# Transformer block on eight cores: the sums of the fourth down pair move from GpSimd to VectorE, and the start of the first sequence is ordered anew

**Trace summary.** One profiled execution on the slowest core, in us unless ns is written; L12 is line 12 of the kernel. 1 busy time (PEld: TensorE's weight loads), 2 busy tenths in 40 slices (PEclk: granted clock), 3 DMA queues, 4 the chain that ended last, 5 costly groups with the idle time before them and its releaser, 6 DMA issues.

```text
span 2569.4 us, 36525 instructions; the slowest of 8 cores (2546.8 to 2569.4 us)
## 1 busy us (share of the span) xinstructions
PE 2464.4 (96%) x11689; PEld 1129.0 (44%) x11689; DVE 1482.8 (58%) x1794; ACT 778.1 (30%) x1164; POOL 645.5 (25%) x1164
## 2 busy tenths in 40 slices
PE   4798999979999999999999999999999999999999
PEld 2354444434444444444444444444444444444444
DVE  4635654346734366766754357767773436676675
ACT  3442242313224324124414323214522432401320
POOL 1882635232311012223311011223330101101110
PEclk9899999989999999999999999999999999999999
DMA  9887789776553554577573355568665356455544
GB/s 230 196 201 161 229 246 252 194 195 236 176 165 75 138 201 161 187 242 253 176 232 89 90 155 204 167 213 291 180 207 157 71 131 213 155 166 212 208 153 164
DMA packets 219257, 473.43 MB, mean 184 GB/s; under 512 B 138816, under 2 KB 147520, under 8 KB 196928
## 3 DMA queue, kind: packets, MB, share of 16 engines
q1 hardware_dynamic: 188096, 369.64, 46.5%
q10 hardware_dynamic: 15120, 76.55, 8.9%
q0 software_dynamic: 15856, 24.91, 7.2%
HBM read 392.43 MB, written 71.57 MB: 181 GB/s over the span
## 4 chain that ended last, share of the span: by engine, by line
PE 88%; DVE 4%; DMA 3%; issue 2%; ACT 2%; POOL 1%; ACTq 0%; DVEq 0%; POOLq 0%; SPq 0%
PE psP L774 24%; PE psS L774 18%; PE psP L873 11%; PE psS L873 10%; PE psP L726 8%; PE psS L694 4%; PE psP L733 4%; PE psP L705 3%; PE psP L902 2%; PE psS L902 1%; DMA acc<-w_out 1%; PE psS L705 1%; DVE tmp L1056 1%; DMA wr<-scr_dn 1%; DVE mx L1012 1%
## 5 line engine op out<-in xcount | busy, mean ns | idle before, releaser
L1056 DVE SCALAR_TENSOR_TENSOR tmp<-psP,tmp 128x1024 f32<-128x1024 f32 x288 | 352.7, 1225 | 358.7 <-PE psP L774 333.1
L774 PE MATMUL psS<-xs,wr 128*128 128x512 bf16 x2304 | 528.6, 379 | 5.4 <-ACT h L1239 5.4
L774 PE MATMUL psP<-xn,wr 128*128 128x512 bf16 x1536 | 367.9, 383 | 21.3 <-DMA wr<-scr_gu 13.9
L647 POOL TENSOR_TENSOR h<-tmp,sil 128x512 bf16<-128x512 f32 x96 | 111.0, 1156 | 1095.7 <-ACT sil L1274 1095.7
L1056 DVE SCALAR_TENSOR_TENSOR tmp<-psS,tmp 128x1024 f32<-128x1024 f32 x288 | 351.0, 1219 | 47.7 <-PE psS L774 45.0
L774 PE MATMUL psP<-xs,wr 128*128 128x512 bf16 x1536 | 364.0, 380 | 2.0 <-DVE xs L945 1.5
L774 PEld LDWEIGHTS psS<-xs,wr 128*128 128x128 bf16 x2304 | 225.2, 98 | 277.9 <-issue 6.8
L774 PEld LDWEIGHTS psP<-xn,wr 128*128 128x128 bf16 x1536 | 150.8, 98 | 205.9 <-issue 28.3
L774 PEld LDWEIGHTS psP<-xs,wr 128*128 128x128 bf16 x1536 | 150.7, 98 | 185.4 <-issue 6.1
L726 PE MATMUL psP<-xn,h 128*128 128x512 bf16 x1024 | 228.5, 382 | 2.3 <-ACT xn L1222 2.3
L1012 DVE TENSOR_REDUCE mx<-psS 128x1 f32<-128x128 f32 (+7 forms) x64 | 82.6, 1290 | 250.1 <-PE psS L696 250.1
(11 more groups left out here) (135 smaller groups left out, 2633.2 us busy)
## 6 DMA issues: line engine op xcount, KB each, us to landing
wr<-scr_gu SPq DMA_DIRECT2D x96, 1024.0 KB, 6.2
wr<-scr_dn SPq DMA_DIRECT2D x98, 896.0 KB, 4.9
wr<-scr_gu SPq DMA_DIRECT2D x96, 768.0 KB, 5.6
acc<-x_t ACTq DMA_DIRECT2D x32, 1024.0 KB, 11.8
out<-acc SPq DMA_DIRECT2D x30, 1024.0 KB, 8.3
xst<-x_in ACTq DMA_DIRECT2D x50, 512.0 KB, 5.6
h<-scr_qkv ACTq DMA_DIRECT2D x9, 1024.0 KB, 12.7
xs<-w_gu POOLq DMA_DIRECT2D x30, 256.0 KB, 7.7
```

The costliest lines, as they stand in the source:

```text
L647: g.tensor_tensor(hpart(0, j), t3[:, 512:1024], sil[:, 0:512], ALU.mult).then_inc(*ev("hp", s, hf, j, C11))
L774: m = t.matmul(ps[:, mat * 512:(mat + 1) * 512], wr[:, w0: w0 + 128], mov, start=(start and dc == 0), stop=(dc == 3), skip_group_check=not ...
L1056: v.scalar_tensor_tensor(dst, ps, sign * DEQ, other, ALU.mult, op).then_inc(*ev("chain", s, hf, j, key))
```

**Timings so far.**

| | before |
|---|---|
| median of 3 runs | 2589.91 us (2589.02 to 2590.94) |
| profiled execution, its own time | 2570.95 us |
| span of its slowest core (5), fastest (7) | 2569.4 us, 2546.8 us |
| granted TensorE clock, core 5 and core 7 | 0.990, 0.993 |
| PE busy, DVE, ACT, POOL | 96%, 58%, 30%, 25% |
| PE busy in 0 to 20, 20 to 40, 40 to 60, 60 to 80 us | 2.02, 10.16, 15.31, 15.45 us |
| PE busy in 100 to 120 us | 10.72 us |
| PE busy in 500 to 520, 520 to 540, 540 to 560 us | 15.03, 11.04, 13.88 us (clock 0.91, 0.74, 0.83) |
| share of DMA in 460 to 480, 500 to 520 us | 0.17, 1.32 |

**Task.**

```python
xn = layernorm(x)                                     # x: 32 x 2048 x 1024, float32
q, k, v = split(xn @ w_qkv.T)                         # inner dimension 512, one head
attn = softmax(causal(q @ k.T / sqrt(512)))
a = (attn @ v) @ w_out.T + b_out
g, u, d = w_gate / 127, w_up / 127, w_down / 127      # int32 weights, hidden 3072
return x + a + (silu(xn @ g.T) * (xn @ u.T)) @ d.T
```

**Patch.** Pair 3 of the plain down projection is treated like pairs 0 to 2: VectorE makes its sums from the ring while the pair is multiplied. The second cast of its weights and GpSimd's five sums go away, and the `x_t` loads and bias additions of that half stand where they stand in all other halves (load at quad 3, bias at quads 6 to 9). At the start, K's weights are loaded only after row tile 3 has landed, the row tiles are loaded in another order, the groups of tiles are (2, 2, 4, 3, 5) instead of (2, 3, 4, 4, 3), statistics of tiles 4 to 7 stand between VectorE's copies of the keys, group 3 is finished ahead of the first scores, and of the last group VectorE makes only the first guess and GpSimd the Newton steps, ahead of its seventh sum. The stores of the cast `w_qkv` follow the stores of the fourth to sixth gate/up piece.

```diff
-FROM_RING = (0, 1, 2)
-DN_PREP = {21: ((3, 0),), 22: ((3, 1),), 23: ((3, 2),), 24: ((3, 3),), 25: ((3, 4),)}
-GROUPS = ((0, 2), (2, 5), (5, 9), (9, 13), (13, 16))
+GROUPS = ((0, 2), (2, 4), (4, 8), (8, 11), (11, 16))
+FIRST_ROWS = {0: (), 1: (4, 5), 2: (6,), 3: (7, 8, 9, 10)}
...
-        o += [("B", 0), ("B", 1), ("G", 0), ("L", 0), ("L", 1), ("T", 0), ("B", 2), ("B", 3), ("B", 4), ("G", 1)]
-        o += [("L", 2), ("T", 1), ("L", 3), ("T", 2), ("L", 4), ("T", 3)]
-    o += [("K", 0, eb) for eb in range(4)] + [("Q", 0, eb) for eb in range(4)]
-    if s == 0:
-        o += [("B", 5), ("B", 6), ("B", 7), ("B", 8), ("G", 2), ("L", 5), ("T", 4)]
-    ahead = {0: [("B", 9), ("B", 10)], 1: [("B", 11), ("B", 12)], 2: [("G", 3)], 4: [("B", 13), ("B", 14)], 5: [("B", 15)], 6: [("G", 4)]}
+        o += [("B", 0), ("B", 1), ("G", 0), ("L", 0), ("L", 1), ("T", 0), ("B", 2), ("B", 3), ("G", 1)]
+        o += [("L", 2), ("T", 1), ("L", 3), ("T", 2), ("T", 3)]
+        o += [("K", 0, 0), ("B", 4), ("K", 0, 1), ("B", 5), ("K", 0, 2), ("B", 6), ("K", 0, 3), ("B", 7), ("G", 2)]
+        o += [("Q", 0, 0), ("Q", 0, 1), ("Q", 0, 2), ("L", 4), ("Q", 0, 3), ("T", 4), ("L", 5), ("B", 8), ("B", 9), ("B", 10), ("G", 3)]
+    else:
+        o += [("K", 0, eb) for eb in range(4)] + [("Q", 0, eb) for eb in range(4)]
+    ahead = {1: [("B", 11), ("B", 12)], 2: [("B", 13)], 3: [("B", 14)], 4: [("B", 15), ("G", 4)]}
...
 (sync_prog: stores)
-                    for p in (0, 2, 1):
-                        q.wait_ge(*at(f"WQ{p}", 0))
-                        q.dma_start(out=scr_qkv[p], ...)
                     for idx in range(GU_FIRST):
                         gu_store(idx)
+                        if idx in (3, 4, 5):
+                            p = (0, 2, 1)[idx - 3]
+                            q.wait_ge(*at(f"WQ{p}", 0))
+                            q.dma_start(out=scr_qkv[p], ...)
...
 (gpsimd_prog)
-            qkv_first(0)
...
+            def newton(s, a, b):
+                ve, y, pr = stf(2, a, b), stf(3, a, b), stf(4, a, b)
+                for k in range(3):
+                    ... y*y; *ve; *-0.5 + 1.5; y*= (four operations, each waited for)
+                g.tensor_tensor(stf(5, a, b), stf(0, a, b), y, ALU.mult).then_inc(*ev("ln", s, b - 1))
...
+            g.wait_ge(*at("LX3", 0, 3))
+            qkv_first(0)
             g.wait_ge(*at("WQ0", 0))
             qkv_first(2)
             g.wait_ge(*at("WQ2", 0))
             qkv_first(1)
...
             for idx in range(GU_FIRST):
+                if idx == 6:
+                    g.wait_ge(*at("nw", 4, "y"))
+                    newton(0, *GROUPS[4])
...
-            def cast_dn(o): ...
-                            for o, k in DN_PREP.get(u, ()):
-                                add_dn(g, o, k)
-                        if s == 0 and u == 20:
-                            cast_dn(3)
...
 (vector_prog, rstd_group)
+                if n == 4:
+                    ... per tile: -mean, var + EPS, then shift, then MAGIC minus it (20 operations on 128x1)
+                    return
...
 (vector_prog, down_plain: for all n, r == 0)
-                        if n in FROM_RING and r == 0:
+                        if r == 0:
                             ...
                                 add_dn(v, n, k)
...
 (scalar_prog)
-                            if s == 0 and hf == 1 and j == 9:
-                                dn_stored(a)
-                                for C in (C21, C22, C12, C11):
-                                    load_acc(s, hf, C)
-                            if j == 3 and s > 0:
+                            if j == 3 and (s > 0 or hf == 1):
...
-                            if 6 <= j < 10 and s > 0:
+                            if 6 <= j < 10 and (s > 0 or hf == 1):
                                 add_bias(s, hf, j - 6)
-                            if s == 0 and hf == 1 and j >= 10:
-                                for C in ((C21, C22), (C12, C11))[j - 10]:
-                                    add_bias(s, hf, C)
```

More of the change, by code:

```diff
@@ L56 @@
 GU_FIRST = 18
-FROM_RING = (0, 1, 2)
-DN_PREP = {21: ((3, 0),), 22: ((3, 1),), 23: ((3, 2),), 24: ((3, 3),), 25: ((3, 4),)}
-DN_LAST = (("DS0", 3, 4), ("DS1", 3, 1), ("DS2", 3, 2), ("DS3", 3, 3))
 MAGIC = float(0x5F3759DF)
-GROUPS = ((0, 2), (2, 5), (5, 9), (9, 13), (13, 16))
+GROUPS = ((0, 2), (2, 4), (4, 8), (8, 11), (11, 16))
+FIRST_ROWS = {0: (), 1: (4, 5), 2: (6,), 3: (7, 8, 9, 10)}
 FIRST_DMA_T = 14
@@ L233, in build_program @@
                  "max", "nm", "ex", "rec", "bn", "pv", "gs", "nw", "gn", "ln0", "ln", "nrm", "stat", "xsum", "cp", "chain", "hm", "sil", "hp", "tsum",
-                 "add", "accb", "gp", "dp", "dr", "BL"]
-        for base, n in (("LX", 8), ("LR", 2), ("XT", 2), ("WQ", 3), ("WS", 3), ("WL", 3), ("RW", 3), ("GS", 3), ("RD", 1), ("DS", 4), ("DR", 2),
+                 "add", "accb", "gp", "dr", "BL"]
+        for base, n in (("LX", 8), ("LR", 2), ("XT", 2), ("WQ", 3), ("WS", 3), ("WL", 3), ("RW", 3), ("GS", 3), ("DS", 4), ("DR", 2),
                         ("WA", 2), ("WB", 2), ("NA", 2), ("NB", 2), ("XL", 4), ("OS", 4), ("PT", 2), ("AT", 2)):
@@ L323, in quarters_dn @@
         def quarters_dn(o):
-            if o in FROM_RING:
-                return [plain_w(o, k // 2)[:, (k % 2) * 1792:(k % 2 + 1) * 1792] for k in range(4)]
-            return [accb[:, k * 1792:(k + 1) * 1792] for k in range(4)]
+            return [plain_w(o, k // 2)[:, (k % 2) * 1792:(k % 2 + 1) * 1792] for k in range(4)]
         def sum_dn(o, k):
[L330 to L333, removed]
+            n = (5 * o + k) % 4
+            return tmpb[:, n * 2048: n * 2048 + 1792]
         def sem_dn(o, k):
-            return f"DS{(5 * FROM_RING.index(o) + k) % 4 if o in FROM_RING else k % 4}"
+            return f"DS{(5 * o + k) % 4}"
         def add_dn(e, o, k):
@@ L341, in add_dn @@
             a, b, op = ((a11, a12, ALU.add), (a21, a22, ALU.add), (a11, a22, ALU.add), (a21, a11, ALU.subtract), (a12, a22, ALU.subtract))[k]
-            e.tensor_tensor(sum_dn(o, k), a, b, op).then_inc(*ev("dr" if o in FROM_RING else "dp", o, k))
+            e.tensor_tensor(sum_dn(o, k), a, b, op).then_inc(*ev("dr", o, k))
         def row_ready(e, s, ti):
@@ L350, in ring_sums_stored @@
         def ring_sums_stored(e):
-            for g in range(5 * len(FROM_RING) - 4, 5 * len(FROM_RING)):
-                e.wait_ge(*at(f"DS{g % 4}", FROM_RING[g // 5], g % 5))
+            for n in range(16, 20):
+                e.wait_ge(*at(f"DS{n % 4}", n // 5, n % 5))
         def ring_stored(e, o):
@@ L364, in dn_stored @@
                 e.wait_ge(*at(f"DR{n}", 3))
-            for n in range(4):
-                e.wait_ge(*at(*DN_LAST[n]))
+            ring_sums_stored(e)
         def dma_t(s, i):
@@ L401, in unit_done @@
                     q.wait_ge(*at("dn", 0, 0, u - NQ, part, 1))
-                    if u - NQ in FROM_RING:
-                        ring_stored(q, u - NQ)
+                    ring_stored(q, u - NQ)
                 else:
@@ L425, in dn_store_raw @@
                 for n, k in ((0, 0), (1, 2)):
[L426 to L429, removed]
+                    q.wait_ge(*at(f"N{'AB'[n]}{slot_of(0, NQ + o)}", o))
                     q.dma_start(out=scr_dn[5 + n][:, o * 1792:(o + 1) * 1792], in_=quarters_dn(o)[k]).then_inc(*ev(f"DR{n}", o, by=16))
             def dn_store(o, k):
-                q.wait_ge(*at("dr" if o in FROM_RING else "dp", o, k))
+                q.wait_ge(*at("dr", o, k))
                 q.dma_start(out=scr_dn[k][:, o * 1792:(o + 1) * 1792], in_=sum_dn(o, k)).then_inc(*ev(sem_dn(o, k), o, k, by=16))
@@ L448, in sync_prog @@
                 if s == 0:
-                    for p in (0, 2, 1):
-                        q.wait_ge(*at(f"WQ{p}", 0))
-                        q.dma_start(out=scr_qkv[p], in_=h[:, 6144 + p * 4096: 6144 + (p + 1) * 4096]).then_inc(*ev(f"WS{p}", by=16))
                     for idx in range(GU_FIRST):
                         gu_store(idx)
+                        if idx in (3, 4, 5):
+                            p = (0, 2, 1)[idx - 3]
+                            q.wait_ge(*at(f"WQ{p}", 0))
+                            q.dma_start(out=scr_qkv[p], in_=h[:, 6144 + p * 4096: 6144 + (p + 1) * 4096]).then_inc(*ev(f"WS{p}", by=16))
                         if idx == GU_FIRST - 4:
@@ L476, in sync_prog @@
                     nxt, nxt2, past, past2 = (unit_at(s, u, by) for by in (1, 2, -1, -2))
-                    if plain(s, u) and u - NQ in FROM_RING:
+                    if plain(s, u):
                         dn_store_raw(u - NQ)
@@ L496, in sync_prog @@
                             store(s, 0, C)
[L497 to L501, removed]
                     if not plain(s, u) and j == NQ + 4:
@@ L556, in rstd_start @@
                 g.tensor_scalar(stf(2, ti), stf(2, ti), EPS, None, ALU.add).then_inc(*ev("pv", s, ti))
+            def newton(s, a, b):
+                ve, y, pr = stf(2, a, b), stf(3, a, b), stf(4, a, b)
```

(51 more changed lines are left out.)

**After the run.** New time over old: 0.9853, so faster.

The changed kernel takes 2550.77 us (median), against 2589.47 us for the kernel before, run beside it: a ratio of 0.9853, 95% interval 0.9828 to 0.9878, so 38.7 us less. The profiled execution took 2551.21 us against 2570.95 us, which is only 19.7 us less. The 19.0 us between these two gains are half of what has to be explained.

What follows compares the result with a forecast made beforehand. TensorE was taken to bound the kernel, so only its waits pay. 20 us (second half of sequence 0) + 1 + 7 (start) = 28, less 3 for the `x_t` load, gave 2565 us, range 2552 to 2581 us.

Steps and rivals of the forecast that it cites:

- the down sums: Second half of sequence 0: waits behind the second cast, slow restarts and the wait ahead of the down projection go, about 20 us.
- the start: K begins at 26 us, not 31.86, counted as 1 us; the last group's Newton steps on GpSimd net about 7 us.
- a load that cost none: The 4 MB `x_t` load, now at quad 3 close behind the output stores: 3 us taken off the gain.
- 15.1 us of waits: Second half of sequence 0: TensorE's 6.1 us behind GpSimd and 9.0 us for weights in the cast's window both go.
- slow restarts: After such waits eight matmuls take 3.57 us instead of 1.9; two restarts add about 4 us.
- the late bias: Bias moved to quads 6 to 9 removes the 3.0 us wait ahead of the down projection.
- The 4.9 us wait: Second half of sequence 0: the other 4.9 us for weights stay, caused by output stores before the cast begins.
- The five sums on VectorE: VectorE's five extra sums fit into the plain stage, as pairs 0 to 2 do the same without a TensorE wait.
- two waits of 14 us in all behind VectorE: At the start: TensorE's 11.4 us wait, caused by the last group's Newton steps, and the other 2.6 us go.
- GpSimd's late refinement: GpSimd refines the last group only after its sixth sum, taken to cost 7 us at tile 11.
- The time before is 2590 us: Base of the predicted 2565 us, after a 28 us gain less 3 us; the prediction does not state it.

Runs made afterwards that it cites:

- the first comparison: The whole change against the kernel before, run beside it: 2550.77 us against 2589.47 us (medians), ratio 0.9853.

**Why the prediction was wrong in size: it had the down sums right, the start wrong, and left out the clock.**

Forecast were 2565 us, 25 us less; measured were 2550.8 us, 38.7 us less, just under the low end of 2552 us. The direction was right. About 20 us of the gain are shown to come from the down sums; the other 19 us are not in the traces of the profiled executions, and for them the runs point to the clock at the start, by counts and not by a direct test. That the forecast missed its range by only 1.2 us is luck: 8 us were counted for a start that brought none where the clock stayed up, 3 us were taken off for a load that cost none, and 19 us stood in no term.

**The main cause of the gain is that the second cast of pair 3's weights is gone, and with it the late x_t load and bias that it forced: about 20 us.** With only this part of the change the kernel took 2555.1 us against 2576.1 us on one chip and 2548.4 us against 2569.3 us on another. With the cast put back as bare transfers, nothing summed, and x_t and bias late as before, it took 2574.8 us, as much as the kernel before. Late x_t and bias alone lengthened the stage concerned, from the second half of sequence 0 to the next keys, by 3.7 us in the mean of the cores (240.6 to 244.3 us); the cast's transfers then brought it to 254.0 us, and what the kernel before has besides, GpSimd's standing and its five sums, to 259.2 us (264.1 us in the kernel with the new start alone, whose second half is the old one, on the chip of the bare transfers). The longest such stage of any core was 244.8 us with neither, 250.5 us with late x_t and bias, 270.0 us with the transfers as well, and 267.1 us in the kernel before. So on the slowest cores, which set the time, the transfers alone cost as much as everything (the stages are from profiled executions, not all on one chip): on the slowest core of the run with bare transfers the weights came 7.2 and 13.2 us late with a DMA share of 1.21 and 1.06.

Point by point:

- *The cast and GpSimd's sums cost 15.1 us of waits and 4 us of slow restarts, the late bias 3 us; about 20 us in all.* Right in size: the stage fell from 259.2 to 240.0 us in the traces of the whole change. The 4.9 us wait that was laid to the output stores stayed, at 5.0 us; no run tests its cause. The parts were split too neatly: the waits for weights and for GpSimd trade against each other, since a core whose weights come later waits less for GpSimd, and without GpSimd's part the slowest core was just as slow.
- *The five sums on VectorE fit into the plain stage.* Right: no wait of TensorE between the plain stage and the second half, which begins at 473.2 us, before at 473.0 us.
- *3 us off for the x_t load at quad 3.* This term cost nothing: no new wait for weights beside it; only 2.7 to 5.5 us for the first down weights on five of eight cores, where the kernel before had 0.7 to 5.5 us on five.
- *The new start brings 8 us, since two waits of 14 us in all behind VectorE go and GpSimd's late refinement costs 7 us at tile 11.* This step failed. The keys began 5 us earlier and the two waits went, which were 14.0 us on the slowest core but 9.6 us in the mean of the cores; but TensorE waited 14.8 to 22.5 us at tile 11 and not 7, 18.6 us in the mean: the first quad began at 211.0 us, before at 210.6 us. What I had not counted is that the freed attention comes to tile 11 earlier: TensorE was ready for it at 90.7 us on the slowest core, before at 101.5 us, while GpSimd's sixth sum ended at 105.3 us, before at 103.1 us, and the Newton steps only at 111.7 us. Nor did the one other place that was tried help. With the refinement ahead of the fifth sum the attention ended 15 us earlier and TensorE then waited 19 to 22 us for operand sums, which wait for GpSimd's eighteenth gate/up sum to be stored; the kernel took 2556.5 us. That sum ended at 212.6 us in the mean there and at 204.8 us in the changed kernel, so the first 210 us have two bounds that are late within a few us of each other, and the change touched one. With the new start alone the kernel measured 1.001 and 1.0017 times the time before on two chips, on neither of which the low clock of the next point was seen.
- *The time before is 2590 us, so 25 us less is 2565 us.* This step failed too. The profiled execution of the kernel before took 2570.95 us, and I took no notice that the timed ones took 19 us more. On one chip, 7 of 8 executions of a kernel with the old start, the new down sums and late x_t and bias had cores with a mean clock near 0.98, and in the profiled one such cores stayed at a granted clock of 0.81 from about 60 to 220 us. So had 8 of 12 executions of the kernel before there; these took 2582 to 2598 us, the four without a median of 2567 us. None of 8 executions of the whole change had such a core, 5 of them on that same chip. That is 18 us in the median of the kernel before (2585.0 us with all executions, 2567.0 us without such cores), and of the size of the 19 us that the traces do not show. The kernel with the old start and late x_t and bias and the changed one differ in these 160 us only by the start, so the counts point to the new start as what keeps the clock up. They are counts of executions on one chip, and the new start alone was never run on it, so this is not shown outright; that the first comparison ran in this state is inferred from its times, since no clocks of those executions of the kernel before are at hand. Which part of the start does it (the loads, the statistics ahead of the queries, or the long wait at tile 11) stays open. The trace speaks against the wait: the low level was there from 61 us on, and on one core it came back after a wait of 14.1 us. Nor is the clock the only thing that the old start adds: one core of that execution reached its first quad as late as 225.2 us by waits of 6.2 and 15.3 us behind VectorE's Newton steps, which the new start does not have.

One reading of the profile held well. The operation of VectorE with two inputs in SBUF on 128x3 elements took 6.25 us beside GpSimd's sums, and 0.16 us where no sum ran (the same line at 120.78 us); in the changed kernel the last group's operations on 128x1, with one input each, took 0.15 us beside such a sum. The timeline of the changed kernel on its slowest core, GpSimd's sum first:

```profile
84.82 1.14 POOL L531 TENSOR_TENSOR xs<-xs 128x512 bf16<-128x512 bf16 x1
...
85.45 0.15 DVE L932 TENSOR_SCALAR st<-mv 128x1 f32<-128x1 f32 x1
...
85.59 0.15 DVE L932 TENSOR_SCALAR st<-mv 128x1 f32<-128x1 f32 x1
```

And of the kernel before, the first and the last of GpSimd's five operations beside the slow one, which ran from 107.05 to 113.30 us:

```profile
107.69 1.17 POOL L542 TENSOR_TENSOR xs<-xs 128x512 bf16<-128x512 bf16 x1
...
112.14 1.14 POOL L547 TENSOR_TENSOR xs<-xs 128x512 bf16<-128x512 bf16 x1
```

The Trainium skill (SBUF — State Buffer, "SBUF: two separate sides") says that GpSimd and VectorE lock one port pair for a whole instruction, and that VectorE needs it in its two-port modes or with two inputs in SBUF. The traces agree on which operations are held, but not on how long: the two-input operation was held until the fifth of GpSimd's operations in a row had ended (113.28 us), and not for one of 1.15 us.

**What to carry to other kernels.**

A bulk transfer that nobody waits for can still set the end: look at what else is on the transfer engines in its window, and judge it on the slowest core and not on the mean, since it makes the cores differ. Before a gain at one wait is counted, ask which other chain ends at the same place; here attention and GpSimd's weight sums ended within a few us of each other, and 15 us won on one were waited for at the other. And where the profiled execution and the timed ones differ by 19 us, the difference is a part of the kernel that the profile does not show, and it needs a place in the sum or in the range.

**What the runs showed of the hardware.**

- In the kernel with the old start, the new down sums and late x_t and bias, the granted TensorE clock of core 4 stayed at 0.81 from about 60 to 220 us, also where TensorE was busy throughout (40.00 of 40.00 us in 140 to 180 us), beside cores of the same execution at 1.00, such as core 7; matmuls of 512 columns then take 436 ns instead of 379 ns, and the core reaches its first quad 29 us later (233.5 and 204.4 us; some 4 us of it is a longer wait). Before it, both cores had waited alike for tile 5 (4.68 us each). Mean clocks near 0.98 came on pairs of neighbouring cores (0 and 1, 2 and 3, 4 and 5, 6 and 7), one pair or several at a time, in most executions on one chip and in none on two others. The reading of 0.81 lies between the two levels of 1.2 and 2.4 GHz and is no mix of both in time. Sixteen such matmuls in a row took, on core 4 and on core 7:

```profile
146.71 4.37 PE L696 MATMUL psP<-h,xn 128*128 128x512 bf16 x16
```

```profile
138.66 3.62 PE L696 MATMUL psP<-h,xn 128*128 128x512 bf16 x16
```

Without the last one's own time that is 262 ns from one start to the next on core 4 and 216 ns on core 7 (an estimate from these rows), and 262 ns again in a row of 24 matmuls (6.47 us at 168.04 us). The Trainium skill (TensorE: Matmul & The Clock Gate, "Seeing it yourself") names a third state of 13/16 of the clock (81.2%), which a current limit gives a whole die. By that rule the level agrees, but not its reach: cores 4 and 5 were at 0.81 while cores 6 and 7 of the same die were at 1.00, and the measurement decides.

- One and the same set of bare transfers (the cast of one pair) cost one core next to nothing and another some 29 us in the same execution (stages of 241.4 and 270.0 us; without the cast and with x_t and bias early 240.6 us in the mean, 244.8 us at most).
